# Band attention: the mask of the maxima moves from VectorE to TensorE, and one maximum covers a piece

### What does this kernel compute?

```python
q = (hidden_states @ Wq + bq) * (1.0 / np.sqrt(HEAD_DIM))      # 16 heads of 16, window 64
k = hidden_states @ Wk + bk
scores = jnp.einsum('bnxhd,bnyhd->bnhxy', q, kb)
band = jnp.abs(y_idx[None, :] - x_idx[:, None] - w) <= w
mask = band[None, :, :] & inb[:, None, :]
scores = jnp.where(mask[None, :, None, :, :], scores, -jnp.inf)
probs = jax.nn.softmax(scores.astype(jnp.float32), axis=-1).astype(v.dtype)
attn = jnp.einsum('bnhxy,bnyhd->bnxhd', probs, vb)
```

### Which lines change?

For each half of a piece TensorE first multiplies an identity with the mask, into the same bank, and adds the product. The mask of the maxima is now kept in bf16. VectorE no longer writes a small memset ahead of a piece, and takes one plain maximum over the bank seen as two halves; pieces whose second tile is the short last one keep one maximum a half. A tensor of 64 columns is allocated behind the smaller mask.

```diff
--- before.py
+++ after.py
@@ -1278,9 +1278,10 @@
             def piece_into(bank, g, h, t):
                 for a in range(2):
                     rows, cols = q_rows(t + a), k_cols(t + a)
-                    mm = pe.matmul(bank[0:rows, 2 * P * a:2 * P * a + cols],
-                                   q_op[0:NPROD, g * HG + h, (t + a) * P:(t + a) * P + rows],
-                                   k_op[0:NPROD, g * HG + h, (t + a) * P:(t + a) * P + cols], start=True, stop=True)
+                    part = bank[0:rows, 2 * P * a:2 * P * a + cols]
+                    pe.matmul(part, identb[:, 0:rows], mask_q[:, band_edge(t), a, 0:cols], start=True, stop=False)
+                    mm = pe.matmul(part, q_op[0:NPROD, g * HG + h, (t + a) * P:(t + a) * P + rows],
+                                   k_op[0:NPROD, g * HG + h, (t + a) * P:(t + a) * P + cols], start=False, stop=True)
                 mm.then_inc(ring_ready, 1)
 
             def flip_maxima(bank, n):
@@ -1389,14 +1390,14 @@
         @block.vector
         def _(dve):
             def piece(bank, place, g, h, t):
-                turn = place % LEAD_BANKS
                 dve.wait_ge(ring_ready, place + 1)
-                dve.memset(held[:, turn:turn + 1], 0.0)
-                for a in range(2):
-                    rows, cols = q_rows(t + a), k_cols(t + a)
-                    op = dve.tensor_tensor_reduce(bank[0:rows, 2 * P * a:2 * P * a + cols], bank[0:rows, 2 * P * a:2 * P * a + cols],
-                                                  mask_q[0:rows, band_edge(t), a, 0:cols], 1.0, LOWEST,
-                                                  ALU.add, ALU.max, accum_out=maxes[0:rows, g % 2, h, t + a:t + a + 1])
+                if t + 1 < BT - 1:
+                    op = dve.reduce_max(maxes[:, g % 2, h, t:t + 2], bank.rearrange("p (a c) -> p a c", a=2), AX.X)
+                else:
+                    for a in range(2):
+                        rows, cols = q_rows(t + a), k_cols(t + a)
+                        op = dve.reduce_max(maxes[0:rows, g % 2, h, t + a:t + a + 1],
+                                            bank[0:rows, 2 * P * a:2 * P * a + cols], AX.X)
                 op.then_inc(ring_read, 1)
 
             def finish_maxima(g, place):
@@ -1827,8 +1828,9 @@
         mu = sb("mu", [P, 2, CH])
         qk_bias = sb("qk_bias", [P, 2, CH])
         v_bias = sb("v_bias", [P, C])
-        mask_q = sb("mask_q", [P, 3, 2, 2 * P])
+        mask_q = sb("mask_q", [P, 3, 2, 2 * P], BF16)
         mask_k = sb("mask_k", [P, 3, 2 * P], BF16)
+        sb("beyond_parts_first", [P, 64])
 
         def project_all(*memory):
             return project(*memory, "proj_a", ident, x, None, [ins[f"L0_attn_a_W{n}"] for n in "qkv"], False,
@@ -1944,7 +1946,7 @@
         "ident": eye, "identb": eye.astype(bf16),
         "mask_q": masked(p[None, :] <= p[:, None]), "mask_k": masked(p[None, :] >= p[:, None]),
         "q_fixed": q_fixed, "k_fixed": k_fixed,
-        "band_q": np.stack([np.stack([band_q(t), band_q(t + 1)], 1) for t in (0, 2, BT - 2)], 1).astype(np.float32),
+        "band_q": np.stack([np.stack([band_q(t), band_q(t + 1)], 1) for t in (0, 2, BT - 2)], 1),
         "band_k": np.stack([band_k(j) for j in (0, 1, BT - 1)], 1),
     }
```

### Where does the old version spend its time?

One profiled execution on the slowest core, in us unless ns is written; L12 is line 12 of the kernel. 1 busy time (PEld: TensorE's weight loads), 2 busy tenths in 40 slices (PEclk: granted clock), 3 DMA queues, 4 the chain that ended last, 5 costly groups with the idle time before them and its releaser, 6 DMA issues. The chain is left out here.

```text
span 634.2 us, 12003 instructions; the slowest of 8 cores (628.7 to 634.2 us)
## 1 busy us (share of the span) xinstructions
PE 556.5 (88%) x4507; PEld 345.5 (54%) x4507; DVE 440.9 (70%) x1308; ACT 299.4 (47%) x543; POOL 186.0 (29%) x282
## 2 busy tenths in 40 slices
PE   2699769999999999999999999788996398999696
PEld 1477424455555555555565654465654166666474
DVE  4667789999998788787566660265377889972751
ACT  1344314656556666666676567132252033435252
POOL 2576411112041411312211577223375000000233
PEclk9799959999999999999999999598999589999899
DMA  6469969506039565000000000000036520000002
GB/s 149 118 121 162 77 68 55 134 4 132 1 81 203 117 141 127 2 2 2 2 2 2 3 3 2 1 0 0 8 78 167 154 56 4 3 2 5 1 16 61
DMA packets 42826, 35.92 MB, mean 57 GB/s; under 512 B 15260, under 2 KB 40672, under 8 KB 42768
## 3 DMA queue, kind: packets, MB, share of 16 engines
q1 hardware_dynamic: 39367, 33.30, 28.4%
q10 hardware_dynamic: 1865, 1.67, 1.0%
q0 software_dynamic: 1536, 0.17, 0.2%
HBM read 19.13 MB, written 5.43 MB: 39 GB/s over the span
## 5 line engine op out<-in xcount | busy, mean ns | idle before, releaser
L1034 DVE TENSOR_REDUCE full_maxes<-full_pM 116x1 f32<-116x444 f32 (+12 forms) x421 | 221.5, 568 | 53.3 <-PE full_pM L908 29.8
L1023 ACT ACTIVATE full_probs<-full_pS 116x696 f32<-116x696 f32 (+4 forms) x320 | 185.1, 628 | 120.0 <-PE full_pS L951 98.6
L905 PE MATMUL full_pM<-full_k_local,full_q_local 117*116 117x401 bf16 (+10 forms) x352 | 118.3, 347 | 2.2 <-DVE full_maxes L1034 1.4
L967 PE MATMUL full_pO<-full_probs,v_far 116*32 116x348 f32 (+4 forms) x1280 | 107.5, 407 | 0.1
L951 PE MATMUL full_pS<-full_q_local,full_k_local 120*116 120x348 bf16 (+4 forms) x512 | 104.7, 282 | 2.8 <-ACT full_probs L1023 2.2
L905 PEld LDWEIGHTS full_pM<-full_k_local,full_q_local 117*116 117x116 bf16 x352 | 43.8, 129 | 63.3 <-DVE full_maxes L1034 53.6
L951 PEld LDWEIGHTS full_pS<-full_q_local,full_k_local 120*116 120x116 bf16 (+1 forms) x512 | 58.5, 131 | 21.2 <-ACT full_probs L1023 10.8
L1386 ACT ACTIVATE band_probs<-band_pS 128x1024 f32<-128x1024 f32 (+2 forms) x40 | 37.6, 941 | 47.0 <-PE band_pS L1322 46.7
L1397 DVE CUSTOM_DVE_ANT_0 band_pM<-band_pM,mask_q 128x256 f32<-128x256 f32 (+1 forms) x138 | 52.6, 440 | 9.5 <-issue 8.7
L967 PEld LDWEIGHTS full_pO<-full_probs,v_far 116*32 116x32 f32 (+1 forms) x1280 | 25.3, 108 | 31.9 <-issue 26.0
L1321 PE MATMUL band_pS<-mask_k,identb 128*128 128x256 bf16 (+2 forms) x160 | 36.7, 273 | 5.3 <-DMA band_q_op<-band_max_parts 5.3
(11 more groups left out here) (215 smaller groups left out, 893.5 us busy)
## 6 DMA issues: line engine op xcount, KB each, us to landing
full_k_local<-k_parts SPq DMA_DIRECT2D x24, 200.5 KB
full_q_local<-q_parts SPq DMA_DIRECT2D x48, 72.5 KB
band_k_op<-band_parts_apart SPq DMA_DIRECT2D x18, 116.0 KB, 2.3
band_q_op<-proj_b_parts SPq DMA_DIRECT2D x12, 116.0 KB, 2.6
band_q_op<-band_parts_apart SPq DMA_DIRECT2D x12, 116.0 KB, 2.3
k_extra<-proj_a_parts SPq DMA_DIRECT2D x12, 111.0 KB, 8.5
full_k_local<-const_k_fixed SPq DMA_DIRECT2D x4, 300.8 KB
x_mid<-in_L_attn_a_x SPq DMA_DIRECT2D x1, 1160.0 KB
```

The costliest lines, as they stand in the source:

```text
L905: mm = pe.matmul(bank[0:QW, 0:p.width], queries(s, h, p.tile * QW, QW, rows), keys(h, p.key, p.width, rows), start=True, stop=not p.diagonal)
L967: mm = pe.matmul(pO[VW * h:VW * (h + 1), unit.lo:unit.width], v_sb[0:rows, unit.tile, g * HG + h], probs[0:rows, u % 2, h, unit.lo:unit.wi ...
L1023: act.activation(probs[0:rows, u % 2, 2 * pair:2 * pair + 2, unit.lo:unit.width], pS[0:rows, pair, :, unit.lo:unit.width], ACT.Exp).then_i ...
L1034: dve.reduce_max(maxes[:, p.turn, row, p.part:p.part + 1], bank[0:QW, 0:p.width], AX.X).then_inc(ring_read, 1)
```

### What were the times without the change?

| what | value |
| --- | --- |
| time, median of 3 runs | 633.73 us (631.41 to 642.42) |
| profiled execution, its time and span | 635.99 us, span 634.2 us (cores 628.7 to 634.2) |
| granted TensorE clock, cores | 0.936 to 0.952 of full speed |
| PE, DVE, ACT, POOL busy | 556.5, 440.9, 299.4, 186.0 us |
| masked maximum of a 128x256 half, on the page | 138 of 160 in pM, 440 ns mean, 52.6 us |
| scores of a unit, mask and product | 160 matmuls each, 273 and 271 ns |
| first scores, idle until the stored maxima landed | 5.3 us |

### Did it help?

Run time went up by 0.78%.

The changed kernel takes 638.34 us (median of 5 runs), the kernel before 633.73 us: a ratio of 1.0078, 95% interval 1.0059 to 1.0097, so 4.9 us longer. Medians here are over all runs, ratios leave disturbed ones out. The prediction was 640 us. The ratio is the better measure of the difference; the two medians differ by 4.6 us.

The account below looks back on a forecast made before the run. The prediction took VectorE as nearly full in the lead, and TensorE as becoming the bound beside the units. Its terms, -2 for the lead, +3.5 for the first six units and +5 for two groups, gave +6.5 us: 640 us, range 630 to 648.

Parts of the forecast that it names:

- Beside the units TensorE becomes the bound.: Beside units 0 to 25: the added mask matmuls exceed TensorE's idle time, 4.4 us against about 2.2 in ten units.
- The price of a mask matmul: On TensorE, two mask matmuls a piece: at most 0.13 us each, about 0.11 us without the tail.
- The two groups of ten units: Beside the units: about 2.2 us of idle TensorE for 4.4 us of new work, plus 2.5 us for each group.
- The first six units: Start of the units: 20 pieces in 13 us with 0.4 us of TensorE idle, so plus 3.5 us.
- The lead: The 20 pieces ahead of the units: cheaper maxima on VectorE save 2 to 3.5 us, 2 of 3 counted as kept.
- the busy DMA queues: Behind the lead: stores of the maxima meet a DMA share of 0.68, one reason to count 2 of 3 us.
- The other reason for caution, the clock: Granted clock of 0.71 in the lead and 0.50 behind it leaves TensorE less room; 2 of 3 us counted.
- The strongest other way: Masks fit into TensorE's gaps, VectorE stays the bound, 80 pieces give back 0.1 us each: 626 us.

### Why was the prediction right?

The main cause of the measured outcome: beside the units of the band attention TensorE, not VectorE, is what the work waits for once the mask matmuls are there. The 120 mask matmuls of groups 1 to 3 cost 11 us: the changed kernel took 638.3 us, and with those matmuls left out 627.1 us. Against them stand 3.1 us gained in the lead (the 20 pieces of group 0, which run ahead of the units) and 3.0 us that cheaper maxima on VectorE give beside the units, but only where TensorE has no masks. Net, 4.9 us longer.

Point by point:

- "Beside the units TensorE becomes the bound." Right, and shown twice. With the mask matmuls kept, giving VectorE its old masked maxima back moved the time from 638.3 to 638.4 us; without them the same swap moved it from 627.1 to 630.8 us. In the trace, TensorE is busy 24.5 of 25.2 us in ten units, and VectorE's waits ahead of its maxima grow from 1.8 to 7.3 us.
- The price of a mask matmul, "about 0.11 us". Right: the four matmuls of a piece start 0.11 us apart. The Trainium skill, "TensorE: Matmul & The Clock Gate", section "Back-to-back issue gap", gives 262 cycles as the gap of an isolated matmul of 256 columns at full clock, which at 2.4 GHz is 0.109 us, an estimate; the trace agrees. Masks of half the columns start 0.06 us before the next matmul, and with them the loss beside the units halved, at the same number of instructions.
- The two groups of ten units, "plus 2.5 us for each". Measured 2.2 and 2.9 us. The step was: 4.4 us of new work less 2.2 us of idle TensorE. TensorE's busy time rose by 4.0 us, not 4.4, and its idle time fell by 1.8 and 1.1 us, not by all of the 2.2; the two errors go against each other. A stretch's idle time on a nearly full engine gave the right size here.
- The first six units, "plus 3.5 us". Mis-sized: 2.6 us on core 0. By the prediction's own terms, 4.4 us of new work less 0.4 us idle, it would be 4.0, and no reason is given for 3.5. The idle time was read from records that overlap and so hide gaps. From 514 to 522 us of the kernel before, VectorE was busy for all 8.0 us, so it was VectorE that set the pace there, and TensorE had more room than its records show. The stretch also starts at a low granted clock in both kernels, 0.50 over its first 4.1 us before and 0.59 over its first 4.0 us after, which these sums leave out.
- The lead, "of 3 us I count 2 as kept". Mis-sized: 3.0 us were kept. A full piece went from 0.77 to 0.60 us on VectorE, as forecast, and the lead up to its last maximum from 15.5 to 12.5 us in the median of the cores. The wait for the stored maxima was 5.8 us before and 5.9 after, so the busy DMA queues took nothing back. The other reason for caution, the clock, was right, but only for some cores: core 0 kept 2.0 us, since its TensorE ran at a granted clock of 0.51 in the first 3.5 us of the lead and made a piece every 0.85 us, slower than VectorE takes one. So it was on three of the eight cores. The other five had a clock of 1.00 there and took a piece every 0.60 us.
- The last stretch, without pieces, for which the sum has nothing: 0.4 us longer on core 0 and in the median of the cores. It was 21.9 us on core 0; with the same mask matmuls and the old maxima it was 21.5, as before, so it isn't the masks. Its cause stays open.
- The strongest other way, that the masks fit into TensorE's gaps and 80 pieces give back 0.1 us each, "which makes it 626 us". Its condition failed. With the masks of the units left out, and so at no cost, the kernel took 627.1 us, 6.1 us less than before where this way had 8.

With the measured sizes the terms are -3.0 for the lead, 2.6, 2.2 and 2.9 beside the units, and 0.4 behind them: 5.1 us, where the prediction had 6.5 and the ratio says 4.9. The terms of the lead and of the first six units were each about 1 us too high; the missing last term took back 0.4.

Reading TensorE's room was the risky step, because its records overlap. The Trainium skill, "Perfetto Trace Analysis", section "Identifying the Most-Contended Engine", says to judge TensorE's headroom by its arithmetic rate against the peak (MFU) and by the busy share of its weight loads, and not by the busy share of the matmuls. Here the weight loads were busy 66% in ten units before (14.68 of 22.3 us) and 72% after (18.10 of 25.2 us). By that share 7.6 us were free before, enough for the 4.0 us of new work, and yet the stretch became 2.9 us longer. The matmul records, 20.47 of 22.3 us busy, gave a room of 1.8 us, which is near what was there, and the measurement decides.

The front ahead of the band is not a large part of the cause. The profiled executions differ there by up to 6 us from core to core, and the changed kernels load a mask of half the size. But from the first matmul of the lead to the last exponential, in the median of the cores, the changed kernel is 5.2 us longer than before (111.1 against 105.8 us), with the change in the lead alone 3.5 shorter, and with the masks of the units left out 6.1 shorter. The whole times say 4.9 longer, 3.1 shorter and 6.1 shorter, so the rest of the program makes at most 0.4 us of the difference.

### What carries over to other kernels?

Price a move of work from one engine to another in each stretch by itself: what the receiver has idle there, and not what the giver saves. In this kernel the same edit gained 3.1 us where TensorE idled half of the time, and lost 8 us where its records showed it busy for 90% of the time or more. Done in the lead alone it takes 630.8 us, faster than both kernels. For an engine whose records overlap, take the price of an instruction from the distance between starts; for the matmuls here it went with their columns (0.06 us for 128, 0.11 for 256).

### What did the runs show of the hardware?

A plain maximum over 128x512 f32 in PSUM took 0.69 us by its record, but 13 of them in a row started 0.60 us apart; two masked maxima over 128x256 with their accumulator reads and a memset took 0.77 us. The short pieces of the lead keep two maxima in both kernels: there a plain maximum of 256 columns started 0.33 us before the next one and a masked one 0.38, and a short piece took 0.54 us instead of 0.64. So at equal width the form that adds the mask and takes the maximum in one instruction was the dearer one, by 0.05 us a half, and one instruction for both halves saved a further 0.07 us a full piece.

At the start of the lead core 0's TensorE was granted 1.2 GHz (0.51 of full speed over 3.5 us, after 2.3 us idle) and its matmuls of 256 columns started 0.21 us apart; then 2.4 GHz, and 0.11 us apart. Five of the eight cores kept 2.4 GHz at the same point of the same program, in the same execution, and their TensorE had been idle for the same 2.3 us:

```profile
481.30:484.80 3.50, 3.50 (x18) 2.49 (x19) 2.10 (x4) 0.00 (x0) 0.00 (x0) 0.51 0.67 182
```

```profile
479.00:482.50 3.50, 3.50 (x32) 2.99 (x32) 2.83 (x5) 0.00 (x0) 0.00 (x0) 1.00 0.67 185
```

The first is core 0 of the changed kernel, the second core 1: 18 matmuls against 32 in 3.5 us. The slow start cost about 1.0 us: up to its last maximum the lead took 13.5 to 13.6 us on the three slow cores and 12.5 on the five others.
